# GpSimd's normalisers two groups ahead and five differences on it, the norm row from its own column, a pair's low parts between drains

## The diff under test

GpSimd makes the scales and shifts of the first two groups at the start, and those of a later group after its additions of two groups before (it then waits for ScalarE's saved copy, since two sets of buffers alternate). The addition (3, 1) is made in its own group. The last five of the eight gumbel differences go from VectorE to GpSimd, after the norms. The row of norms in PSUM is made from the column itself, broadcast as the matmul's stationary operand against the identity; the eight scaled identities are gone. The high and low parts of the two plain pairs are made earlier: ScalarE's second set in the first step of the common neighbours and no longer in the third, VectorE's ahead of the first two multiplications by the mask. Of the third pair's low parts, the last three on VectorE are put between the first drains of that pair.

```diff
@@ -96,7 +96,6 @@
         x_sum = xring[:, 4, :]
         x_nrm = xring[:, 5, :]
         x_sq = xring[:, 6, :]
-        diag_n = xring[:, 7, :]
         c16 = xring[:, 4:8, :].rearrange("p a n -> p (a n)").bitcast(fp16).rearrange(
             "p (a n) -> p a n", n=N)
         m16 = goutf.bitcast(fp16).rearrange("p (a n) -> p a n", n=N)
@@ -180,7 +179,7 @@
         sq_made = sem("sq_made")
         norm_done = sem("norm_done")
         norms_made = sem("norms_made")
-        diagn_made = sem("diagn_made")
+        rnorm_made = sem("rnorm_made")
         rnrow_done = sem("rnrow_done")
         xnrm_made = sem("xnrm_made")
         sim_done = sem("sim_done")
@@ -405,18 +404,29 @@
                 pool.wait_ge(pool_added, it * POOL_N + (POOL_ADDS.index((u, k)) + 1))
                 nc.gpsimd.tensor_tensor(pool_sum, pool_sum, h_of(u, k, first), ALU.add).then_inc(pool_added, 1)
 
-            def pass1(it, first):
+
+            def pass1(it, first, last):
                 for u in range(4):
-                    spread(u % 2, it * 4 + (u + 1), rstd_made, it * 12 + (base1 + 3 * u))
-                    if u == 0 and not first:
-                        add(it - 1, 3, 1, False)
-                    add(it, u, 0, first)
-
-            pass1(0, True)
-            with pool.Fori(1, GROUPS // 4) as it:
-                pass1(it, False)
-            add(GROUPS // 4 - 1, 3, 1, False)
-
+                    for k in range(4):
+                        if (u, k) in POOL_ADDS:
+                            add(it, u, k, first)
+                    if not (last and u >= 2):
+                        pool.wait_ge(rn_saved, it * 4 + (u + 1))
+                        spread(u % 2, it * 4 + (u + 3), rstd_made, it * 12 + (base1 + 3 * u + 6))
+
+            for u in range(2):
+                spread(u, u + 1, rstd_made, base1 + 3 * u)
+            pass1(0, True, False)
+            with pool.Fori(1, GROUPS // 4 - 1) as it:
+                pass1(it, False, False)
+            pass1(GROUPS // 4 - 1, False, True)
+
+
+            pool.wait_ge(rnorm_made, 1)
+            for i in range(3, NB):
+                pool.wait_ge(g_loaded[i], 16)
+                nc.gpsimd.tensor_tensor(less[i], gum[i][:, 1:2 * N:2], gum[i][:, 0:2 * N:2],
+                                        ALU.subtract).then_inc(less_made, 1)
 
 
         @block.scalar
@@ -497,10 +507,10 @@
                     act.wait_ge(upper_done, i + 1)
                     nc.scalar.activation(c16[:, i, (i + 1) * P:N], row_ps[i % 3][:, (i + 1) * P:N],
                                          ACT.Copy).then_inc(c16_made, 1)
+                if i == 0:
+                    act.wait_ge(a_lo_made, 6)
+                    high_plain(1)
                 if i >= 1:
-                    if i == 2:
-                        act.wait_ge(a_lo_made, 6)
-                        high_plain(1)
                     act.wait_ge(m_made, i)
                     nc.scalar.activation(a_m[:, i - 1, :], m16[:, i - 1, :], ACT.Square).then_inc(a_made, 1)
 
@@ -713,10 +723,7 @@
             link(nc.vector.tensor_scalar(col_y[:, :], col_s[:, :], TINY, None, ALU.max))
             link(nc.vector.reciprocal(rnorm[:, :], col_y[:, :]))
             refine(norm_ps, rnorm[:, :])
-            link(nc.vector.tensor_scalar(rnorm[:, :], rnorm[:, :], 1.0 / (B * NORM_EPS), None, ALU.min))
-            for j in range(NB):
-                nc.vector.tensor_scalar(diag_n[:, j * P:(j + 1) * P], ident[:, :], rnorm[:, j:j + 1], None,
-                                        ALU.mult).then_inc(diagn_made, 1)
+            nc.vector.tensor_scalar(rnorm[:, :], rnorm[:, :], 1.0 / (B * NORM_EPS), None, ALU.min).then_inc(rnorm_made, 1)
             dve.wait_ge(xsum_made, 2)
             for h in range(2):
                 dve.wait_ge(rnrow_done, h + 1)
@@ -738,22 +745,18 @@
                 dve.wait_ge(less_made, i + 1)
                 nc.vector.tensor_tensor(adj_m[:, i, c0:c1], big[i % 2][:, c0:c1], less[i][:, c0:c1],
                                         ALU.is_gt).then_inc(adj_made, 1)
-                if p <= 4:
-                    make_less(p + 3)
-
-
             for i in range(1, NB, 2):
                 dve.wait_ge(sym_done, i + 1)
                 nc.vector.tensor_scalar(nm_m[:, i, :], sym_ps[i], 1.0, None, ALU.min).then_inc(nm_odd, 1)
 
             for i in range(NB):
+                if i < 2:
+                    for e in range(2):
+                        low_plain(i, e)
                 if i == 0:
                     dve.wait_ge(c16_made, 1)
                 else:
                     dve.wait_ge(common_done, i)
-                if i in (0, 3):
-                    for e in range(2):
-                        low_plain(i // 3, e)
 
                 nc.vector.tensor_tensor(m16[:, i, :], row_ps[i % 3], adj_m[:, i, :], ALU.mult).then_inc(m_made, 1)
 
@@ -858,12 +861,8 @@
             nc.vector.tensor_tensor(s_3, a_e0[:, 0:HALF], a_e1[:, 0:HALF], ALU.subtract).then_inc(s_made, 1)
             plain_out(1, 0, 1)
             plain_out(1, 1, 1)
-            dve.wait_ge(s_made, 3)
+            dve.wait_ge(s_made, 4)
             low_op(2, 4, op_rest(0, OP_S4, 1), s_4, op_rest(0, OP_S4, 0))
-            dve.wait_ge(s_made, 4)
-            low_op(2, 5, op_rest(0, OP_S3, 1), s_3, op_rest(0, OP_S3, 0))
-            low_op(2, 6, op_rest(0, OP_A22, 1), a_e1[:, HALF:N], op_rest(0, OP_A22, 0))
-            low_t(4, T_4, quarter(1, 0))
 
             def first_of(p, u, i, bank, e, c):
 
@@ -892,7 +891,7 @@
                     dve.wait_ge(xw2_done, 2 * m + (e - 1))
                 nc.vector.tensor_tensor(h16[e][:, 1, :], h32[e], h16[e][:, 0, :], ALU.subtract).then_inc(h_lo, 1)
 
-            def pair(p, u, n, kept, more):
+            def pair(p, u, n, kept, more, opening):
 
                 x, par = x_bank[u % 2], (u + 1) % 2
                 streamed = n is not None and not kept
@@ -913,7 +912,11 @@
                 first_of(p, u, 1, x, 0, 0)
                 if streamed:
                     low_h(m, 0)
+                if opening:
+                    low_op(2, 5, op_rest(0, OP_S3, 1), s_3, op_rest(0, OP_S3, 0))
                 first_of(p, u, 2, z_bank, 1, 1)
+                if opening:
+                    low_op(2, 6, op_rest(0, OP_A22, 1), kept_xw(5)[:, HALF:N], op_rest(0, OP_A22, 0))
                 if streamed:
                     low_h(m, 1)
                     if more:
@@ -921,6 +924,8 @@
                                               rn_two((p - u) // 4 * 2 + (u + CACHED // 4) // 2,
                                                      u % 2 * 2)).then_inc(rn_ready, 1)
                 first_of(p, u, 3, x, 0, 1)
+                if opening:
+                    low_t(4, T_4, quarter(1, 0))
                 if n is not None:
                     dve.wait_ge(prod_done, 7 * p)
                     low_op(n, 1, op_e0(par, 1), a_e0, op_e0(par, 0))
@@ -953,9 +958,9 @@
                         continue
                     p = it * 4 + u
                     if last and u == 3:
-                        pair(p, u, None, False, False)
+                        pair(p, u, None, False, False, False)
                     else:
-                        pair(p, u, p + 1, first and u == 2, not (last and u == 2))
+                        pair(p, u, p + 1, first and u == 2, not (last and u == 2), first and u == 2)
 
             pass2(0, True, False)
             with dve.Fori(1, PAIRS // 4 - 1) as it:
@@ -1025,9 +1030,9 @@
             kept_entry(5)
             pe.wait_ge(xw_kept, 5)
 
+            pe.wait_ge(rnorm_made, 1)
             for j in range(NB):
-                pe.wait_ge(diagn_made, j + 1)
-                mm = nc.tensor.matmul(big[1][:, j * P:(j + 1) * P], ones[:, :], diag_n[:, j * P:(j + 1) * P],
+                mm = nc.tensor.matmul(big[1][:, j * P:(j + 1) * P], rnorm[:, j:j + 1].broadcast_to([P, P]), ident[:, :],
                                       start=True, stop=True)
                 if (j + 1) * P % HALF == 0:
                     mm.then_inc(rnrow_done, 1)
```

## The computation

```python
h = relu(layernorm(x))                     # x: (64, 128, 1024), over the last axis
xp = transpose(h, (2, 0, 1))               # (1024 nodes, 64, 128)
x_avg = xp.mean(axis=1)
x_norm = x_avg / max(norm(x_avg, axis=-1), 1e-12)
sim = (x_norm @ x_norm.T + 1.0) * 0.5
adj = (sim + gumbel[:, 0] > 1.0 - sim + gumbel[:, 1])        # 1024 x 1024
adj_sym = clip(adj + adj.T, 0, 1); nmask = clip(adj_sym + eye, 0, 1)
common = nmask @ nmask.T
valid = adj_sym * (common > 1.0) > 0
W = adj * where(valid, common / common.max() * common, 0.0)
deg = W.sum(axis=0); dinv = where(deg > 0, deg ** -0.5, 0.0)
Wn = dinv[:, None] * W * dinv[None, :]
out = einsum('sd,sbt->dbt', Wn, einsum('nbt,to->nbo', xp, weight)) + bias
return x + transpose(out, (1, 2, 0))
```

## Where the time went without the edit

| | |
|---|---|
| time, median of 3 runs | 845.06 us (844.61 to 845.88) |
| the profiled execution | 845.77 us, span 843.9 us |
| busy PE, DVE, ACT, POOL | 808.4 (96%), 601.0 (71%), 452.7 (54%), 75.1 (9%) us |
| granted TensorE clock | 0.997 of full speed over the span |
| DMA | 109.47 MB, mean 130 GB/s |
| stretch 40 to 60 us, busy of 20 us | PE 18.74, DVE 19.87, ACT 16.79, POOL 14.36; DMA 408 GB/s |
| stretch 120 to 130 us, busy of 10 us | PE 9.72, DVE 10.00, ACT 0, POOL 0 |
| stretch 150 to 160 us, busy of 10 us | PE 9.54, DVE 6.80, ACT 7.22, POOL 0 |

### Its profile

One profiled execution on the slowest core, in us unless ns is written; L12 is line 12 of the kernel. 1 busy time (PEld: TensorE's weight loads), 2 busy tenths in 40 slices (PEclk: granted clock), 3 DMA queues, 4 the chain that ended last, 5 costly groups with the idle time before them and its releaser, 6 DMA issues.

```text
span 843.9 us, 13485 instructions
## 1 busy us (share of the span) xinstructions
PE 808.4 (96%) x4718; PEld 419.3 (50%) x4718; DVE 601.0 (71%) x917; ACT 452.7 (54%) x514; POOL 75.1 (9%) x97
## 2 busy tenths in 40 slices
PE   2998899999899999999999999999999999999998
PEld 1543364644345555555555555555555555555553
DVE  7999476799766666666666666666666666666663
ACT  3888742654355555555555555555555555555550
POOL 3777710000000000000000000000000000000000
PEclk9999999999999999999999999999999999999999
DMA  9999922013322222222222222222222222222111
GB/s 361 405 396 354 389 89 100 2 50 139 111 100 100 101 100 100 100 99 99 99 99 99 99 99 99 99 99 99 99 99 99 99 99 99 99 102 111 56 56 75
DMA packets 29401, 109.47 MB, mean 130 GB/s; under 512 B 3392, under 2 KB 3520, under 8 KB 28352
## 3 DMA queue, kind: packets, MB, share of 16 engines
q1 hardware_dynamic: 29376, 109.13, 34.0%
HBM read 75.56 MB, written 33.55 MB: 129 GB/s over the span
## 4 chain that ended last, share of the span: by engine, by line
PE 84%; issue 5%; DVE 5%; ACT 3%; POOL 3%; DMA 1%; POOLq 0%; SPq 0%; ACTq 0%; DVEq 0%
PE psum L1162 63%; PE psum L1153 9%; PE psum L1175 4%; PE psum L997 3%; ACT tt L425 1%; POOL rn L394 1%; PE psum L1112 1%; PE psum L979 1%; DMA xring<-in_x_dram 1%; DVE tt L739 1%; PE psum L1066 1%; DVE gout L758 1%; POOL tt L406 0%; DVE region_a L692 0%; PE psum L1038 0%
## 5 line engine op out<-in xcount | busy, mean ns | idle before, releaser
L1162 PE MATMUL psum<-tt,aop 128*128 128x512 f16 x1260 | 280.8, 381 | 3.2 <-DVE gout L876 3.2
L1162 PE MATMUL psum<-tt,region_a 128*128 128x512 f16 x1260 | 279.1, 379 | 0.4 <-DVE gout L876 0.4
L1162 PEld LDWEIGHTS psum<-tt,aop 128*128 128x128 f16 x1260 | 122.3, 98 | 146.9 <-issue 6.1
L1162 PEld LDWEIGHTS psum<-tt,region_a 128*128 128x128 f16 x1260 | 122.1, 98 | 142.6 <-issue 0.9
L885 DVE SCALAR_TENSOR_TENSOR gout<-psum,w_back,gout 128x512 f32<-128x512 f32 x90 | 67.4, 749 | 64.8 <-PE psum L1162 64.8
L876 DVE SCALAR_TENSOR_TENSOR gout<-psum,w_back,xring 128x512 f32<-128x512 f32 x120 | 89.4, 746 | 25.6 <-PE psum L1162 24.4
L580 ACT ACTIVATE s<-psum 128x512 f32<-128x512 f32 x28 | 16.7, 597 | 152.8 <-PE psum L1153 152.8
L893 DVE TENSOR_TENSOR region_a<-region_a 128x1024 f16<-128x1024 f32 x56 | 68.6, 1225 | 32.9 <-ACT region_a L571 32.9
L1153 PEld LDWEIGHTS psum<-w,region_a 128*128 128x128 f16 x1344 | 79.7, 98 | 13.4 <-issue 0.5
L1153 PE MATMUL psum<-w,region_a 128*128 128x128 f16 x1344 | 84.2, 219 | 0.0
L474 ACT ACTIVATE region_a<-s 128x512 f16<-128x512 f32 x60 | 37.8, 630 | 70.0 <-DVE s L943 27.8
(11 more groups left out here) (146 smaller groups left out, 682.4 us busy)
## 6 DMA issues: line engine op xcount, KB each, us to landing
xring<-in_x_dram SPq DMA_DIRECT2D x96, 512.0 KB, 4.7
out_dram<-gout SPq DMA_DIRECT2D x62, 512.0 KB, 2.7
region_a<-in_x_dram SPq DMA_DIRECT2D x32, 512.0 KB, 9.7
region_a<-in_L_gnn_gumbel_dram SPq DMA_DIRECT2D x3, 1024.0 KB, 6.9
gout<-in_L_gnn_gumbel_dram SPq DMA_DIRECT2D x2, 1024.0 KB, 9.0
xring<-in_L_gnn_gumbel_dram SPq DMA_DIRECT2D x2, 1024.0 KB, 12.8
tt<-in_L_gnn_gumbel_dram SPq DMA_DIRECT2D x1, 1024.0 KB, 11.9
out_dram<-gout SPq DMA_DIRECT2D x4, 256.0 KB, 2.0
```

The lines of the kernel that those rows point to most:

```text
L1162: mm = nc.tensor.matmul(bank, a[:, j * P:(j + 1) * P], tt[:, t, part, j, :], start=(opens and j == 0 and a is hi and part == 0), stop=(j = ...
```

## A guess before measuring

The prediction took a ring of GpSimd and ScalarE to bound the first pass, and TensorE mostly the later stages. Its terms, 7.2 + 0.3 + 0.6 + 1.3 + 3.0 = 12.4 us, gave about 832.6 us, range 829.5 to 837.0.

## Timing with the edit

Run time went down by 1.7%.

The changed kernel takes 829.86 us (median of 4 runs, 829.49 to 830.13), the kernel before beside it 844.84 us (844.33 to 845.88). The ratio is 0.9827, with a 95% interval of 0.9815 to 0.9839. That is 15.0 us less, where 12.4 were predicted; the time lies inside the stated range, at its lower edge.

A forecast was written before the change was run, and what follows sets the result against it.

The forecast's parts named there:

- The first pass, said to bring 7.2 us: First pass: with scales two groups ahead, GpSimd and ScalarE follow VectorE; TensorE ends near 103.5 us, not 110.7: 7.2 us.
- The norm row, said to bring 0.3 us: Between first pass and similarities: the norm row starts when the column is there, saving 0.3 us.
- The similarities, said to bring 0.6 us: Similarities: differences take 6 us off VectorE, but TensorE is already 9.72 of 10 us busy, so 0.6 us.
- the strongest way to a slower kernel: Similarities: GpSimd's strided differences take 6 us or more each, slowing VectorE; comparisons wait over 12 us: about 848 us; slower 0.03.
- The common neighbours, said to bring 1.3 us: Common neighbours: ScalarE's and VectorE's plain parts leave the path; TensorE's largest named wait 1.2 us, 1.3 with small ones.
- The third pair, said to bring 3.0 us: Third pair: three low parts behind VectorE's first drain save nearly all of TensorE's 3.2 us wait, 3.0 us.

## Afterwards

### Why the prediction was right in sign and mostly in size

**The main cause.** Over half of the 15.0 us come from the order of GpSimd's work in the first pass. In the kernel before, ScalarE's first tile of a group, GpSimd's addition of it (2.36 us) and the next group's scales behind that addition made a ring of 5.8 us a group, for 4.64 us of ScalarE's work, and TensorE, which adds up the tiles, stood idle for 7.4 us waiting for them from 43 us on. With the scales two groups ahead it stood idle for 0.17 us, and the stretch from VectorE's first complete statistics to the sum over all tiles fell from 99.32 to 91.03 us, 8.3 us. With the new order alone in the old kernel it was 91.01 us, and with the old order put back into the new kernel 99.18. The kernel took 835.0 us with the new order alone, against 844.7, and 838.65 us with the old order and all the rest, against 829.86. The new order also makes one of GpSimd's additions in its own group; that part was not tried apart from the scales.

**The first pass, said to bring 7.2 us: the mechanism held, the term was 1.1 us short.** I argued that ScalarE would follow VectorE, that the last group would start about 2 us after VectorE's last statistics, and that TensorE, with its backlog of matmuls and a kept entry, would end the pass. All of that is in the trace: from the last statistics' aggregation (90.32 us) to the sum (101.83) it took 11.5 us, against 11.6 in my sum (91.94 to 103.5). What failed is that I took the time of VectorE's last statistics as fixed. They came 80.5 us after its first complete ones, and now come 79.5 us after them; with the new order alone it was 79.5 too, and with the old order put back 80.4. This is 1.0 of the 1.1 us by count; that earlier statistics are what brought the earlier sum is not shown, since TensorE was full from 43 us on but for 0.17 us. The traces show no wait of the statistics for GpSimd's scales. With the old order put back, VectorE's last group took 5.88 us, with a wait of 0.37 us for a load of x, against 5.27 in the changed kernel, and from 70 to 80 us the loads moved 322 GB/s against 410. So loads came later; that they waited for buffers which ScalarE freed late is argued and not shown by a run of its own. One group of the old kernel (5.67 us, near 34 to 39 us) took 5.2 us with the old order put back, so the order is not what made that one long.

**The norm row, said to bring 0.3 us:** from the sum over the tiles to the first similarity matmul the changed kernel gained 0.33 us. With GpSimd's new order alone this stretch was as long as before, 7.54 us. The norm row was not tried by itself.

**The similarities, said to bring 0.6 us: 1.04 us.** TensorE's 9.72 of 10 us of busy time were read as a ceiling on the gain. But this was a window from 120 to 130 us, and it left out the first rows. From its first similarity matmul to the one behind the sixteenth TensorE needed 7.73 us, where VectorE's pairs of 1.22 us instructions held it up, and now 6.97: 0.76 of the 1.04 us. With the differences put back on VectorE the kernel lost 1.0 us. GpSimd needed under 1.9 us for a difference, not the 2.4 of its addition, and the strongest way to a slower kernel (6 us or more each) did not come near. Its price was not added up rightly either: a wait of 12 us on top of 832.6 is 844.6 us, the old time, and the stated 848 us need 3.4 us more.

**The common neighbours, said to bring 1.3 us: 1.81 us.** The step that fell short was again to read the gain from one named wait of 1.2 us plus small ones. With the old placement put back TensorE waited 1.17 us for VectorE and 0.32 us for ScalarE right behind it, and the kernel reached the third pair 1.81 us later; 0.3 us of it has no name in the trace.

**The third pair, said to bring 3.0 us: 1.94 us from the stall itself.** I wrote that with three low parts behind the first drain nearly all of the 3.2 us wait is saved. The wait shrank to 1.31 us. Its next holder was ScalarE: the drain reads x with the bias added, and ScalarE does these two additions (2.17 us from 207.15) only after the pair's high parts, as this line of the changed kernel's timeline shows, so VectorE stood idle for 1.38 us ahead of the drain (no run moved these additions):

```profile
207.15 2.17 ACT L525 ACTIVATE xring<-xring,bias_c 128x1024 f32<-128x1024 f32 x2
```

A wait in the profile names the engine that came last. I should have asked who would come last once that engine was early.

**The clock, not in the prediction at all: 1.7 us in the profiled executions, open in the timed ones.** In the profiled execution of the old kernel the 60 matmuls behind the 3.25 us stall took 14.80 us, at a granted clock of 0.64 and then 0.76 of full speed; in the changed kernel, behind a stall of 1.31 us, they took 13.11 us at 1.00. That is 1.69 us less, which in the profile makes up for what the third pair's term lacked; 0.08 us of it went in a longer wait behind. Two runs of the old kernel at a mean clock of 1.000 took 844.24 and 844.70 us, hardly less than the others, so how much of the timed 15.0 us is the clock stays open.

The sum by the two traces is 8.3 + 0.3 + 1.0 + 1.8 + 1.9 + 1.6 = 14.9 us for 15.0 timed. The prediction's 12.4 was low in three terms (1.1, 0.4 and 0.5 us) and in the clock (1.6), and high in one (1.1). That it came within 2.6 us is in part luck, since the third pair's excess covered the first pass's lack.

### What to carry to other kernels

Follow a wait round its whole ring before pricing it: an engine that is idle for 1 us per group while its group's work is 4.64 us and its period 5.78 is held by a loop through others, and making the small, early-needed result (here scales that take 1.8 us) ahead of the large, late-needed one (an addition of 2.36 us) broke it here, for 8.3 us. When a wait on one engine is removed, look for the second-latest input of the waiting instruction; the gain ends there. A stall of TensorE (3.25 us here) can cost its own length and then 1.5 to 1.7 us more in the clock behind it, in some executions and not in others, so compare times together with the granted clock of each run.

### What the runs showed of the hardware that was not expected

**The clock behind a stall varies by run.** After TensorE had been idle for 3.23 to 3.25 us its clock fell in the profiled runs of the old kernel and of the one with the first pass alone changed, and did not in two profiled runs with the low parts put back. Behind a stall of 1.3 us the clock stayed at 1.00 in the profiled runs. Of the runs of kernels with the long stall, 16 of 23 have a mean clock of 0.998 or less; of those with the short one, none of 16. The run with the first pass alone shows the lower level most cleanly, in its windows:

```profile
211.50:214.85 3.35, 0.10 (x2) 0.03 (x2) 3.35 (x4) 1.26 (x2) 0.00 (x0) 0.95 1.01 336
214.85:217.50 2.65, 2.65 (x7) 1.00 (x8) 0.51 (x1) 0.28 (x1) 0.00 (x0) 0.50 0.48 196
217.50:220.50 3.00, 3.00 (x15) 1.28 (x14) 1.35 (x2) 0.00 (x0) 0.00 (x0) 0.93 0.00 0
```

0.50 is half speed, the lower of TensorE's two levels. The Trainium skill, "TensorE: Matmul & The Clock Gate", section "What's actually happening", gives the two levels as 1.2 GHz when idle and 2.4 GHz when busy; the 0.50 behind the idle stretch and the 1.00 elsewhere agree. With the clock at 1.000 the kernel with the low parts put back took 832.0 and 832.5 us, below it 833.4 to 834.6 us. The kernel with the first pass alone changed took 834.9 to 835.1 us in three runs at 1.000 and 836.15 us in the one at 0.998. So in these two kernels the runs at the lower mean clock are longer, by about 1 us at least. But with the old order put back into the new kernel the two runs at 1.000 were the longer ones (839.25 and 840.50 us against 838.04 and 838.05 at 0.999), and two runs of the old kernel at 1.000 took 844.24 and 844.70 us, where the twelve others took 844.54 to 845.73 us. So the mean clock does not order the times by itself. Between runs at 1.000 alone, the order of the first pass brought 9.1 to 9.8 us, still more than the 8.3 us of its stretch, so the clock does not explain the 1.4 us between them. The arrival of the first loads alone differs by up to 1.6 us between traces. What the clock is worth in the timed runs of the old kernel stays open between 0 and about 1.7 us; a kernel that holds the clock fixed over the same stall was not tried.

**VectorE and GpSimd slowed each other when both read SBUF.** In the timeline of the changed kernel GpSimd's three additions from 92.69 us take 8.17 us, where 7.1 would be three times 2.36, and VectorE's difference at 92.77 us beside them takes 3.37 us. Alone it takes 1.22:

```profile
103.03 1.22 DVE L702 TENSOR_TENSOR gout<-gout 128x1024 f32<-128x1024 f32 x1
...
109.72 1.04 DVE L733 COPY rn_pair<-rn_kept 128x4 f32<-128x4 f32 x1
```

GpSimd's first addition ended at 95.05 us and VectorE's difference 1.1 us later, and GpSimd's three additions together took 1.1 us too long: VectorE seems to have waited for the first addition and the next addition for VectorE. The small copy beside GpSimd's differences took 1.04 us and ended with the second of them (110.76 and 110.74 us); it took 0.16 in the kernel before, and 0.16 again with the differences put back on VectorE. The comparisons, with one input in PSUM, kept their 1.22 us beside the same differences. The Trainium skill, "SBUF — State Buffer", section "Who interferes with whom", says that a VectorE instruction with two SBUF inputs contends with a GpSimd instruction that reads SBUF, and that one with at most one such input, outside the two-port modes, does not. The trace agrees for the additions and the comparisons. The copy has one input and was slowed all the same; whether it ran in a two-port mode no run here shows. Neither slow instruction was on the path here: the sum over the tiles waited for TensorE, and TensorE's first 16 similarity matmuls ran without a gap from 109.04 us (7.13 us).

**GpSimd's difference of every second element is faster than its addition of whole rows:** 1.89 us against 2.36 us for the same 128x1024 fp32 elements written.
